# One x tile loaded earlier, masked scores in two tiles, and a new order of steps on five engines

## The chip, the cores and the metric

The kernel runs on all 8 cores of one Trainium2 chip. Each core computes one of the 8 batch entries, with its own copy of all weights, and the cores exchange nothing. The time is the device time of the slowest core, in microseconds (us). A core has TensorE (PE in the rows, with PEld for its weight loads), VectorE (DVE), ScalarE (ACT), GpSimd (POOL) and SyncE (SP), which here only issues DMAs. Each engine works through its own instructions in the order in which they are written.

## The reference

```python
def ffn(x, W_r, W_k, W_v, mu_r, mu_k):          # applied to layernorm(x), residual weight 0.5
    x_prev = shift x by one token (zeros first)
    xr = mu_r * x + (1 - mu_r) * x_prev
    xk = mu_k * x + (1 - mu_k) * x_prev
    return sigmoid(xr @ W_r.T) * (relu(xk @ W_k.T) ** 2 @ W_v.T)

def attn(x, W_Q, W_K, W_V, W_g_w, W_g_b, W_O, decay_log):     # applied to layernorm(x)
    q, k = elu(x @ W_Q.T) + 1, elu(x @ W_K.T) + 1;  v = x @ W_V.T      # 8 heads of 64
    gamma = sigmoid(decay_log)                                         # one per head
    for each token t:  S = gamma * S + k_t v_t^T;  z = gamma * z + k_t
                       y_t = (S^T q_t) / (z . q_t + 1e-6)
    return (y * sigmoid(x @ W_g_w.T + W_g_b)) @ W_O.T

x = x + 0.5 * ffn(layernorm(x));  x = x + attn(layernorm(x));  x = x + 0.5 * ffn(layernorm(x))
```

x is 8 x 1024 x 256 in float32, so a core holds 1024 tokens of 256 features.

## The kernel before

**Tiling.** The 1024 tokens are 4 groups of 256 (g) and 8 chunks of 128 (c). The first FFN has steps 0 to 3, one for each group; the second FFN has steps 4 to 7. Projections q, k and g (the gate) have two steps for each group, v has one for each chunk. The recurrence of the attention is done by chunks: `scores:c` multiplies q with k on TensorE into `ps_qk`, `masked:c` on VectorE multiplies that with the decay mask into `at`, `within:c` and `across:c` sum the outputs into `ps_num` from `at` and from the state `S`, `state:c` forms the new outer products, `s_add:n` on VectorE adds them to the decayed state `Sd`, which `s_decay:n` on GpSimd makes. There are two `s_add` and two `s_decay` for a chunk. `outputs:c` on VectorE divides and writes `y`. Most matrix products are made in three passes, high times high, high times low and low times high; so each operand X has a high part (`xth`, `mixh`, `ksh`, `yh`, `wh_*`, written by ScalarE) and a low part (`xtl`, `mixl`, `ksl`, `yl`, `wl_*`, written by VectorE or GpSimd). Steps 0 and 1 of the first FFN use the plain weights and need no parts.

**The start.** The x tile of step 0 is loaded in two halves (SyncE and ScalarE queues), normalised, and turned by TensorE (`turn:0`). `warm:n` are n products of a blank tile on TensorE whose result nobody reads; they stand between the first steps. The trace shows each as two instructions. Step 1 goes: x tile 1 arrives, `stats:1` and `moments:1` on VectorE, `rstd:1` on GpSimd, `norm:1` on ScalarE, `turn:1` on TensorE. `b_norm:0` on ScalarE and `b_turn:0` on TensorE start the attention.

**The order.** Five tables of text (PE_ORDER, ACT_ORDER, DVE_ORDER, POOL_ORDER, SP_ORDER) hold the order of the steps on each engine, and `for step, n in steps(PE_ORDER): does[step](*n)` and its like issue them. An engine that waits holds up all that stands behind in its table. Steps whose name ends on `_low`, and `residual`, `q_decay`, `k_decay`, may stand in VectorE's or in GpSimd's table; the same function is called with either engine.

**PSUM.** `ring` has four banks. TensorE's results take them in turn, by PE_ORDER, and a step may begin when the reader of the tile four places before it is done (`emptied`).

**Loads.** SyncE issues the loads of x and of the weights one after the other at the start; later it moves transposed blocks between partitions (`b_move`, `k_move`, `y_move`) in the order of SP_ORDER.

Of the kernel before, what the change touches and what calls it, by code (L numbers as in the profile page):

```python
# [58 lines left out]
mix_r:0b norm:2 mix_k:1 mix_r:1 ffn_out:0a ffn_out:0b stats:3 residual:0b moments:3 b_stats:0a b_stats:0b b_moments:0
gammas:0 norm:3 mix_k:2 mix_r:2 ffn_out:1 mix_k_low:2 residual:1 b_stats:1 first_low:0 b_moments:1 mix_k:3 mix_r:3  # L60
powers:0 w_low:k q_phi:0 mask:0 b_norm:1 mix_r_low:2 b_flip:1 q_phi:1 mix_k_low:3 k_phi:0 k_flip:0 ffn_out:2 k_phi:1
k_flip:1 b_stats:2 mask:1 b_moments:2 w_low:o q_decay:0 square_low:3 masked:0 k_phi:2 q_phi:2 s_add:0 b_flip:2 k_phi:3
s_add:1 outputs:0 ffn_out:3 y_flip:0 k_flip:2 masked:1 b_stats:3 b_moments:3 k_flip:3 q_phi:3 x_low:2 gated:0 s_add:2
s_add:3 b_flip:3 outputs:1 q_phi:4 masked:2 y_flip:1 k_phi:4 s_add:4 k_flip:4 k_phi:5 k_flip:5 s_add:5 outputs:2
q_phi:5 gated:1 b_residual:0 masked:3 q_phi:6 y_flip:2 s_add:6 s_add:7 k_phi:6 masked:4 outputs:3 b_residual:1 gated:2
s_add:8 stats:4 y_flip:3 moments:4 k_phi:7 masked:5 s_add:9 k_flip:6 k_flip:7 outputs:4 s_add:10 gated:3 y_flip:4
s_add:11 q_phi:7 b_residual:2 b_residual:3 mix_k:4 stats:5 mix_r:4 moments:5 outputs:5 masked:6 gated:4 y_flip:5
s_add:12 s_add:13 outputs:6 mix_k:5 mix_r:5 masked:7 gated:5 s_add:14 b_residual:4 y_low:5 gated:6 outputs:7
b_residual:5 stats:6 moments:6 gated:7a gated:7b mix_k_low:5 norm:6 y_low:7a b_residual:6 stats:7a b_residual:7
stats:7b mix_k:6 moments:7 mix_r:6 mix_k_low:6 norm:7a norm:7b mix_r_low:6 ffn_out:4 mix_k:7a mix_k:7b mix_r:7a  # L70
mix_r:7b ffn_out:5 mix_k_low:7b square_low:6 square:7a square:7b mix_r_low:7b square_low:7a ffn_out:6 residual:6
ffn_out:7a residual:7a ffn_out:7b residual:7b
# [3 lines left out]
mix_r_low:3 w_low:v residual:2 x_low:1 b_rstd:2 k_decay:0 q_decay:1 s_decay:1 residual:3 q_decay:2 k_decay:1 s_decay:2
b_rstd:3 s_decay:3 s_decay:4 y_low:0 k_decay:2 q_decay:3 s_decay:5 x_low:3 s_decay:6 k_decay:3 y_low:1 s_decay:7
q_decay:4 s_decay:8 k_decay:4 q_decay:5 s_decay:9 y_low:2 s_decay:10 k_decay:5 rstd:4 s_decay:11 y_low:3 s_decay:12
q_decay:6 q_decay:7 k_decay:6 rstd:5 k_decay:7 s_decay:13 mix_k_low:4 s_decay:14 y_low:4 mix_r_low:4 y_low:6 rstd:6
# [1177 lines left out]
```

## Time and profile before

| | before |
|---|---|
| profiled execution, slowest core to the end | 136.03 us |
| its span, first to last instruction | 134.2 us (cores: 133.2 to 134.2) |
| three other runs | 136.96, 152.74, 153.46 us (median 152.74) |
| TensorE busy | 128.4 us, 96% of the span |
| VectorE / ScalarE / GpSimd busy | 105.2 / 95.5 / 80.4 us |
| TensorE clock granted on the profiled core | 0.996 of full |

The profile is of one execution on one core, the slowest. A row of the timeline gives the start of a group of equal instructions, how long the group lasted, what it was, and in brackets how long the engine had stood idle and who ended that. Matmul rows overlap: what a group costs TensorE is the distance from its start to the start of the next row.

### The profile page before, as it was taken

How to read it: one execution, taken by the hardware profiler on the slowest of the kernel's cores; microseconds unless marked ns; L12 is line 12 of the kernel's file. 1: busy time of each engine (PE TensorE's matmuls, PEld its weight loads, DVE VectorE, ACT ScalarE, POOL GpSimd, SP SyncE). 2: the span in 40 equal slices, each digit the busy share in tenths (PEclk: the TensorE clock that was granted, in tenths of full speed). 3: DMA queues.
4: the chain of work that ended last, by engine and by line, in shares of the span. 5: the costliest groups of instructions: out<-in, count | busy, mean ns of one | idle time of the engine just before them, and what ended most of it. 6: DMA issues, size and time to landing. Idle time of an engine off the chain costs nothing.

```text
span 134.2 us, 4714 instructions; the slowest of 8 cores (133.2 to 134.2 us)
## 1 busy us (share of the span) xinstructions
PE 128.4 (96%) x1786; PEld 119.5 (89%) x1786; DVE 105.2 (78%) x242; ACT 95.5 (71%) x195; POOL 80.4 (60%) x113
## 2 busy tenths in 40 slices
PE   6998998999999999999999999999999999999990
PEld 6997886999998999879999898889979899999990
DVE  0558998999799669966899577985977898695783
ACT  3269989999969690599472625399699717889940
POOL 5239449540897931945854693668959433647730
PEclk9999999999999999999999999999999999999998
DMA  3999910000114102442321630154002000000224
GB/s 116 181 338 297 326 74 7 2 0 0 43 43 122 40 0 45 101 121 56 78 51 41 154 84 4 48 137 125 17 0 72 14 7 0 0 0 5 83 78 156
DMA packets 10679, 10.28 MB, mean 77 GB/s; under 512 B 1312, under 2 KB 9248, under 8 KB 10656
## 3 DMA queue, kind: packets, MB, share of 16 engines
q1 hardware_dynamic: 10368, 9.84, 26.5%
q8 instruction: 14, 0.23, 0.9%
q10 hardware_dynamic: 288, 0.14, 0.4%
q14 instruction: 9, 0.07, 0.2%
HBM read 4.47 MB, written 1.05 MB: 41 GB/s over the span
## 4 chain that ended last, share of the span: by engine, by line
PE 86%; ACT 7%; issue 2%; DVE 2%; ACTq 0%; DVEq 0%
PE ring L994 63%; PE ps_num L1018 4%; PE ps_num L1168 4%; PE ring L1190 3%; PE ring L1030 3%; PE ps_num L1140 3%; PE ps_qk L1130 3%; ACT mix_r L622 2%; PE ring L1059 1%; ACT xn_b L571 1%; ACT ksq L642 1%; ACT xn_f L571 1%; PE ring L1199 1%; ACT mix_k L622 1%; DVE fout L848 1%
## 5 line engine op out<-in xcount | busy, mean ns | idle before, releaser
L540 POOL TENSOR_TENSOR Sd<-S,power 128x260 f32<-128x260 f32 x14 | 9.1, 653 | 10.9 <-DVE S L915 10.9
L487 POOL TENSOR_TENSOR yl<-yg,yh 128x512 fp32r<-128x512 f32 (+1 forms) x7 | 8.5, 1211 | 8.7 <-ACT yh L723 4.0
L782 DVE BATCH_NORM_STATS2 bn<-X 128x6 f32<-128x256 f32 x24 | 9.0, 414 | 3.4 <-DMA X<-x 2.9
L529 POOL TENSOR_TENSOR rs<-ve,m_half 128x2 f32<-128x2 f32 x12 | 8.7, 722 | 3.4 <-DVE ve L792 2.5
L455 POOL TENSOR_TENSOR ksl<-ksq,ksh 128x512 fp32r<-128x512 f32 (+1 forms) x4 | 4.6, 1160 | 9.8 <-ACT ksh L658 5.4
L685 ACT ACTIVATE ex_q<-ring 128x512 f32<-128x512 f32 x8 | 4.8, 594 | 8.0 <-PE ring L994 8.0
L1018 PE MATMUL ps_num<-blank 128*128 128x128 f32 x54 | 9.2, 343 | 1.1 <-DVE blank L738 1.1
L915 DVE TENSOR_TENSOR S<-Sd,ring 128x260 f32<-128x260 f32 x14 | 5.8, 414 | 5.1 <-POOL Sd L540 3.4
L1018 PEld LDWEIGHTS ps_num<-blank 128*128 128x128 f32 x54 | 8.8, 254 | 1.1 <-DVE blank L738 1.1
L465 POOL TENSOR_TENSOR X<-X,fout 128x512 f32<-128x512 f32 (+1 forms) x5 | 6.0, 1192 | 6.0 <-DVE fout L848 3.0
L829 DVE SCALAR_TENSOR_TENSOR mix_k<-ring,small_sb,mix_k 128x256 f32<-128x256 f32 x16 | 7.0, 477 | 3.2 <-issue 1.6
L685 ACT ACTIVATE ex_k<-ring 128x512 f32<-128x512 f32 x8 | 4.8, 599 | 6.5 <-PE ring L994 5.7
L498 POOL TENSOR_TENSOR kd<-kt,dmask 128x512 f32<-128x512 f32 x8 | 8.5, 1060 | 1.5 <-PE ring L1190 1.5
L890 DVE STREAM_TRANSPOSE raw_<-phi_k 128x512 f32<-128x512 f32 x8 | 8.8, 1103 | 0.1
L479 POOL TENSOR_TENSOR qd<-phi_q,power 128x512 f32<-128x512 f32 x7 | 8.5, 1212 | 0.2 <-POOL qd L479 0.2
L702 ACT ACTIVATE gate<-ring,half_b 128x256 f32<-128x256 f32 x16 | 6.7, 474 | 2.6 <-PE ring L994 2.6
L876 DVE SCALAR_TENSOR_TENSOR phi_q<-ring,ex_q 128x512 f32<-128x512 f32 x8 | 5.5, 682 | 3.0 <-ACT ex_q L689 3.0
L876 DVE SCALAR_TENSOR_TENSOR phi_k<-ring,ex_k 128x512 f32<-128x512 f32 x8 | 5.4, 679 | 2.3 <-ACT ex_k L689 2.3
L622 ACT ACTIVATE mix_r<-xt,rest 128x256 f32<-128x256 f32 x16 | 7.2, 497 | 0.0
L829 DVE SCALAR_TENSOR_TENSOR mix_r<-ring,small_sb,mix_r 128x256 f32<-128x256 f32 x16 | 6.9, 475 | 0.3 <-issue 0.2
L1140 PE MATMUL ps_num<-vv,at 64*64 64x65 f32 x256 | 7.0, 220 | 0.0
L723 ACT ACTIVATE yh<-yg 128x512 fp32r<-128x512 f32 (+1 forms) x9 | 5.1, 577 | 2.6 <-issue 1.8
(155 smaller groups left out, 441.8 us busy)
## 6 DMA issues: line engine op xcount, KB each, us to landing
kt<-raw_ SPq DMA_DIRECT2D x16, 128.0 KB, 2.6
yt<-raw_ SPq DMA_DIRECT2D x24, 64.0 KB, 2.3
out<-X SPq DMA_DIRECT2D x8, 128.0 KB, 2.0
X<-x SPq DMA_DIRECT2D x3, 256.0 KB, 6.6
xn_f<-xn_f SPq DMA_DIRECT2D x12, 64.0 KB, 2.2
phi_k<-w_k SPq DMA_DIRECT2D x1, 512.0 KB, 7.5
phi_q<-w_q SPq DMA_DIRECT2D x1, 512.0 KB, 9.2
qd<-w_v SPq DMA_DIRECT2D x1, 512.0 KB, 10.2
```

The costliest lines, as they stand in the source:

```text
L479: eng.tensor_tensor(qd[g % 2][:, pairs, :].rearrange("p d (n t) -> p d n t", n=2 * Z), qk["q"][g % 2][:, pairs, :].rearrange("p d (n t) -> ...
L529: pool.tensor_tensor(rs[:, at_, :], ve[:, at_, :], m_half[:, :], ALU.pow).then_inc(s_rstd[key], 1)
L540: pool.tensor_tensor(Sd[:, :, :], S[n % STATES][:, :, :], power[:, :, HALF:HALF + 1].to_broadcast((P, PT, V1)), ALU.mult).then_inc(s_Sd, 1)
L622: last = act.activation(mix[m][j % 2][:, k, :], xt[:, k, g * GT:(g + 1) * GT], ACT.Copy, scale=share[:, k:k + 1])
L685: act.activation(ex[m][:, :, :], tile(m, i)[:, :].rearrange("p (d t) -> p d t", d=2), ACT.Relu, scale=-1.0).then_inc(s_neg[m], 1)
L782: last = dve.bn_stats(bn[:, at_, z, :], X[:, Z * g + z, :])
L829: last = dve.scalar_tensor_tensor(mix[m][j % 2][:, k, :], tile("turn", j)[:, k * GT:(k + 1) * GT], mu[:, k:k + 1], mix[m][j % 2][:, k, :], ...
L876: dve.scalar_tensor_tensor(qk[m][g % 2][:, 2 * d:2 * d + 2, :], tile(m, i)[:, :].rearrange("p (d t) -> p d t", d=2), 1.0, ex[m][:, :, :], ...
L890: dve.transpose(kf.rearrange("p (m d c) -> p m d c", m=BLOCKS, d=PT * Z)[:, :, 2 * h * Z:(2 * h + 2) * Z, :], qk["k"][g % 2][:, 2 * h:2 * ...
L994: return pe.matmul(out, *((weight, data) if weights_stay else (data, weight)), start=start, stop=stop)
L1018: pe.matmul(ps_num[:, 0, 0:P], blank[:, :], blank[:, :], start=True, stop=True)
L1140: return pe.matmul(num(d, e)[half_of(h), :], at[half_of(f), d, e, :], vv[c % 4][half_of(f), 2 * d + e, :], start=start, stop=stop)
```

## The change

Five things change, none of them in what is computed.

- SyncE issues the load of x tile 1 ahead of that of the weight fr.
- `at` has two tiles, chosen by the chunk's parity. `masked:c` waits for the products of chunk c - 2 to have been read, where it waited for those of chunk c - 1; `within` and `across` read the tile of their chunk. The memory for the second tile was there (it stages the weight o at the start).
- Steps change engine. From GpSimd to VectorE: `k_decay` 2, 4, 7; `mix_r_low` 3, 5 and the half 7a; `q_decay` 1, 3; `residual` 2, 5; `square_low` 5 and the half 7b; `w_low` fk and v; `y_low` 1, 3 and the half 7b. From VectorE to GpSimd: `square_low` 3 and the half 7a.
- All engines have a new order.
- SyncE issues `k_move:1` ahead of `y_move:0`.

```diff
             sp.dma_start(X[:, 0, :], x_d[0, :, 0, :]).then_inc(s_x0[0], 16)
             load_w("fk")
+            load_x(1)
             load_w("fr")
-            load_x(1)
             load_w("fv")
...
-        at = at_[:, 0, :].rearrange("p (d e t) -> p d e t", e=2, d=PT)
+        at = [at_[:, b, :].rearrange("p (d e t) -> p d e t", e=2, d=PT) for b in range(2)]
...
             def masked(c):
                 dve.wait_ge(s_qk, c + 1)
                 dve.wait_ge(s_mask, 2)
-                if c:
-                    dve.wait_ge(s_num, c)
-                else:
+                if c >= 2:
+                    dve.wait_ge(s_num, c - 1)
+                if c == 0:
                     dve.wait_ge(s_wl["o"], 1)
...
 POOL_ORDER = """
-rstd:0 w_low:fr rstd:1 rstd:2 w_low:fv w_low:fk residual:0a rstd:3 b_rstd:0 w_low:q w_low:g b_rstd:1 square_low:2
+rstd:0 rstd:1 w_low:fr rstd:2 residual:0a rstd:3 b_rstd:0 w_low:q w_low:g b_rstd:1 w_low:fv square_low:2 x_low:1
...
 ACT_ORDER = """
-w_high:fk rests:0 prev_k:0 w_high:fr turned:0 w_high:fv relu:0a prev_r:0 relu:0b norm:1 w_high:k turned:1 square:0b
+w_high:fk rests:0 prev_k:0 w_high:fr turned:0 prev_r:0 relu:0a relu:0b norm:1 w_high:k turned:1 square:0b prev_k:1
```

**VectorE at the start**, before, from the first normalisation (`xn_f` written from X) on; the rows with `bn` are `stats`, those with `mv` are `moments`, `mix_k` and `mix_r` are the token mixing of step 0:

```order
L797 TENSOR_SCALAR xn_f<-X,mv,rs 128x256 x2
L829 SCALAR_TENSOR_TENSOR mix_k<-ring,small_sb,mix_k 128x256 x2
L782 BN_STATS bn<-X 128x6 x2
L788 BN_AGGR mv<-bn 128x2 x2
L782 BN_STATS bn<-X 128x6 x2
L788 BN_AGGR mv<-bn 128x2 x2
L839 TENSOR_TENSOR ksq<-ring,ksq 128x256
L829 SCALAR_TENSOR_TENSOR mix_r<-ring,small_sb,mix_r 128x256 x2
```

The same place in the changed kernel:

```order
L797 TENSOR_SCALAR xn_f<-X,mv,rs 128x256 x2
L425 TENSOR_TENSOR wl_fk<-raw_,wh_fk 128x512
L782 BN_STATS bn<-X 128x6 x2
L829 SCALAR_TENSOR_TENSOR mix_k<-ring,small_sb,mix_k 128x256 x2
L788 BN_AGGR mv<-bn 128x2 x2
L782 BN_STATS bn<-X 128x6 x2
L829 SCALAR_TENSOR_TENSOR mix_r<-ring,small_sb,mix_r 128x256 x2
L788 BN_AGGR mv<-bn 128x2 x2
L839 TENSOR_TENSOR ksq<-ring,ksq 128x256
```

The low part of weight fk and the statistics of x tile 1 now stand ahead of `mix_k:0`.

**TensorE at chunk 6**, before: the turn of step 5 (line 1030) between `within:6` (line 1140) and `across:6` (lines 1168 and 1140), then `g:6`:

```order
L1130 MATMUL ps_qk<-phi_q,phi_k 64x64 x16
L1140 MATMUL ps_num<-vv,at 64x65 x8
L1030 MATMUL ring<-ident,xn_f 128x128 x4
L1168 MATMUL ps_num<-S,qd 64x65 x16
L1140 MATMUL ps_num<-vv,at 64x65 x8
L994 MATMUL ring<-xth,wh_g 128x256 x4
```

In the changed kernel:

```order
L1140 MATMUL ps_num<-vv,at 64x65 x8
L1130 MATMUL ps_qk<-phi_q,phi_k 64x64 x16
L1168 MATMUL ps_num<-S,qd 64x65 x16
L1140 MATMUL ps_num<-vv,at 64x65 x8
L1030 MATMUL ring<-ident,xn_f 128x128 x4
L994 MATMUL ring<-xth,wh_g 128x256 x4
```

The turn has moved behind `across:6`, next to the large products.

**VectorE at chunk 2**, before, with buffer numbers: `s_add:2` and `s_add:3` (S3, S0), `b_flip:3` (line 862), `outputs:1`, `q_phi:4`, `masked:2`:

```order
L915 TENSOR_TENSOR S3<-Sd,ring 128x260
L915 TENSOR_TENSOR S0<-Sd,ring 128x260
L862 STREAM_TRANSPOSE xn_f0<-xn_b 128x512
L922 TENSOR_SCALAR den<-ps_num 128x8
L924 RECIPROCAL rden<-den 128x16
L934 TENSOR_TENSOR y<-ps_num,rden 128x4x4x32
L876 SCALAR_TENSOR_TENSOR phi_q0<-ring,ex_q 128x512
L900 TENSOR_TENSOR at<-ps_qk,dmask 128x2x4x64
```

In the changed kernel:

```order
L900 TENSOR_TENSOR at<-ps_qk,dmask 128x2x4x64
L437 TENSOR_TENSOR xtl0<-xn_f1,xth0 128x4x4x32
L915 TENSOR_TENSOR S3<-Sd,ring 128x260
L862 STREAM_TRANSPOSE xn_f0<-xn_b 128x512
L498 TENSOR_TENSOR kd<-kt,dmask 128x512
L915 TENSOR_TENSOR S0<-Sd,ring 128x260
L876 SCALAR_TENSOR_TENSOR phi_q0<-ring,ex_q 128x512
L922 TENSOR_SCALAR den<-ps_num 128x8
```

`masked:2` is now ahead of `s_add:2` and of `outputs:1`, and `b_flip:3` and `k_decay:2` (line 498, from GpSimd) stand ahead of `s_add:3`.

## Rows read from the trace of the kernel before

**Rows 1.** The page: span, and TensorE's busy time, share, instructions.

```profile
span 134.2 us, 4714 instructions; the slowest of 8 cores (133.2 to 134.2 us)
PE 128.4 (96%) x1786; PEld 119.5 (89%) x1786; DVE 105.2 (78%) x242; ACT 95.5 (71%) x195; POOL 80.4 (60%) x113
```

**Rows 2.** Waits of TensorE: engine, line, waited for, us in total, times, longest.

```profile
PE ring L1030 <- ACT xn_b L571: 0.7, 1, 0.7
PE ring L1030 <- ACT xn_f L571: 0.5, 1, 0.5
PE ps_num L1168 <- issue: 0.2, 1, 0.2
PE ring L1030 <- DVE mix_r L829: 0.2, 1, 0.2
```

**Rows 3.** Timeline of TensorE, start: us, us lasted, engine, line, what, idle before.

```profile
10.70 1.72 PE L1018 MATMUL ps_num<-blank 128*128 128x128 f32 x14
12.88 0.63 PE L1030 MATMUL ring<-ident,xn_f 128*128 128x128 f32 x4 [0.46 <-ACT xn_f L571]
...
23.68 0.63 PE L1030 MATMUL ring<-ident,xn_b 128*128 128x128 f32 x4 [0.66 <-ACT xn_b L571]
```

**Rows 4.** Timeline of ScalarE, start.

```profile
9.74 0.62 ACT L565 ACTIVATE wh_fv<-raw_ 128x512 fp32r<-128x512 f32 x1
...
11.65 1.09 ACT L571 ACTIVATE xn_f<-X,nm,rs 128x256 f32<-128x256 f32 x2
```

**Rows 5.** Timeline of VectorE, start.

```profile
8.26 0.88 DVE L829 SCALAR_TENSOR_TENSOR mix_k<-ring,small_sb,mix_k 128x256 f32<-128x256 f32 x2 [1.49 <-ACT mix_k L624]
9.05 0.74 DVE L782 BATCH_NORM_STATS2 bn<-X 128x6 f32<-128x256 f32 x2
9.82 0.25 DVE L788 BATCH_NORM_AGGREGATE mv<-bn 128x2 f32<-128x6 f32 x2
...
12.77 2.37 DVE L797 TENSOR_SCALAR xn_f<-X,mv,rs 128x256 f32<-128x256 f32 x2 [0.38 <-ACT xn_f L571]
```

**Rows 6.** Timeline of GpSimd, start.

```profile
11.36 0.20 POOL L534 TENSOR_TENSOR nm<-minus,rs 128x2 f32<-128x2 f32 x1
...
12.43 1.27 POOL L425 TENSOR_TENSOR wl_fv<-raw_,wh_fv 128x512 fp32r<-128x512 f32 x1
13.67 1.32 POOL L425 TENSOR_TENSOR wl_fk<-raw_,wh_fk 128x512 fp32r<-128x512 f32 x1
```

**Rows 7.** Loads: x tiles 1 to 3 (ns of an issue, first and last), landing; weight fr.

```profile
L368 SPq DMA_DIRECT2D X<-x x3: 432/432/649, 2.1 to 5.2; - x3
...
DMA to landing us min/median/max: 6.0/6.6/10.6
...
raw_<-w_fr SPq DMA_DIRECT2D x1, 256.0 KB, 5.4
```

**Rows 8.** Timeline of TensorE: a turn among small products, and one among large.

```profile
99.85 0.66 PE L1030 MATMUL ring<-ident,xn_f 128*128 128x128 f32 x4
100.43 0.70 PE L1168 MATMUL ps_num<-S,qd 64*64 64x65 f32 x32
...
91.62 0.60 PE L1030 MATMUL ring<-ident,xn_f 128*128 128x128 f32 x4
91.98 0.73 PE L994 MATMUL ring<-wh_o,yh 128*128 128x256 f32 x4
```

**Rows 9.** Groups by line and form: busy us, mean ns, idle before them.

```profile
L900 DVE TENSOR_TENSOR at<-ps_qk,dmask 128x512 f32<-128x512 f32 x8 | 5.4, 675 | 0.0
L498 POOL TENSOR_TENSOR kd<-kt,dmask 128x512 f32<-128x512 f32 x8 | 8.5, 1060 | 1.5 <-PE ring L1190 1.5
L446 DVE TENSOR_TENSOR mixl_k<-mix_k,mixh_k 128x512 fp32r<-128x512 f32 (+1 forms) x5 | 3.3, 663 | 0.3 <-ACT mixh_k L632 0.2
```

**Rows 10.** Busy time in two stretches (PE, PEld, DVE, ACT, POOL).

```profile
24.00:60.00 36.00, 36.00 (x446) 34.15 (x447) 30.98 (x65) 28.88 (x58) 21.92 (x23) 1.00 0.19 46
60.00:90.00 30.00, 29.82 (x653) 27.12 (x645) 24.45 (x51) 17.50 (x36) 19.45 (x24) 1.00 0.29 71
```

More of the change, by code:

```diff
@@ L59 @@
[L59 to L72, printed above, removed]
+stats:0a stats:0b moments:0 norm:0a norm:0b w_low:fk stats:1 mix_k:0a mix_k:0b moments:1 stats:2 mix_r:0a mix_r:0b
@@ new lines @@
+moments:2 square:0a norm:2 w_low:k mix_k:1 mix_r:1 ffn_out:0a stats:3 ffn_out:0b moments:3 residual:0b b_stats:0a
+b_stats:0b b_moments:0 norm:3 mix_k:2 mix_r:2 gammas:0 ffn_out:1 mix_k_low:2 residual:1 b_stats:1 first_low:0
+b_moments:1 mix_k:3 mix_r:3 mask:0 b_norm:1 q_phi:0 mask:1 mix_r_low:2 b_flip:1 powers:0 mix_r_low:3 k_phi:0 k_flip:0
+q_phi:1 q_decay:0 k_phi:1 mix_k_low:3 ffn_out:2 k_flip:1 residual:2 w_low:o w_low:v b_stats:2 q_decay:1 masked:0
+q_phi:2 b_moments:2 k_phi:2 k_flip:2 k_phi:3 s_add:0 b_flip:2 ffn_out:3 s_add:1 k_flip:3 outputs:0 q_phi:3 b_stats:3
@@ new lines @@
+y_flip:0 masked:1 b_moments:3 q_decay:3 masked:2 x_low:2 s_add:2 b_flip:3 k_decay:2 s_add:3 q_phi:4 outputs:1 k_phi:4
+s_add:4 gated:0 y_flip:1 s_add:5 k_phi:5 masked:3 k_flip:4 q_phi:5 k_flip:5 outputs:2 b_residual:0 q_phi:6 gated:1
+s_add:6 y_flip:2 y_low:1 s_add:7 masked:4 k_phi:6 k_decay:4 outputs:3 b_residual:1 k_phi:7 gated:2 y_flip:3 s_add:8
+stats:4 s_add:9 moments:4 k_flip:6 k_flip:7 masked:5 s_add:10 outputs:4 gated:3 s_add:11 y_flip:4 y_low:3 q_phi:7
+b_residual:2 b_residual:3 mix_k:4 stats:5 mix_r:4 moments:5 masked:6 outputs:5 gated:4 s_add:12 y_flip:5 s_add:13
@@ new lines @@
+masked:7 outputs:6 k_decay:7 mix_k:5 mix_r:5 gated:5 s_add:14 b_residual:4 y_low:5 gated:6 outputs:7 b_residual:5
+stats:6 moments:6 gated:7a gated:7b mix_r_low:5 norm:6 y_low:7a y_low:7b b_residual:6 mix_k_low:5 stats:7a
+b_residual:7 stats:7b mix_k:6 moments:7 mix_r:6 norm:7a norm:7b square_low:5 mix_r_low:6 ffn_out:4 mix_k_low:6
+mix_k:7a mix_k:7b mix_r:7a mix_r:7b ffn_out:5 mix_k_low:7b residual:5 mix_r_low:7a square_low:6 square:7a mix_r_low:7b
+square:7b ffn_out:6 square_low:7b residual:6 ffn_out:7a residual:7a ffn_out:7b residual:7b
@@ L73 @@
 """
 POOL_ORDER = """
-rstd:0 w_low:fr rstd:1 rstd:2 w_low:fv w_low:fk residual:0a rstd:3 b_rstd:0 w_low:q w_low:g b_rstd:1 square_low:2
[L76 to L79, printed above, removed]
@@ L81 @@
+mix_r_low:4 y_low:6 rstd:6 square_low:4 rstd:7 residual:4 mix_k_low:7a square_low:7a
 """
 SP_ORDER = """
-b_move:1 k_move:0 b_move:2 y_move:0 k_move:1 b_move:3 y_move:1 k_move:2 y_move:2 y_move:3 k_move:3 y_move:4 y_move:5
+b_move:1 k_move:0 b_move:2 k_move:1 y_move:0 b_move:3 y_move:1 k_move:2 y_move:2 y_move:3 k_move:3 y_move:4 y_move:5
 """
```

43 lines of the change are left out of this document (22 added, 21 removed).

## The prediction

> **What bounds the kernel now.** First the page's table of busy times: TensorE is busy for 128.4 of 134.2 us, VectorE for 105.2, GpSimd for 80.4 [rows 1]. A busy share is an average, so next the waits of TensorE: apart from 1.1 us at the very start there are four, 0.7 for ScalarE's `xn_b` (`b_norm:0`), 0.5 for its `xn_f` (`norm:1`), 0.2 for `mix_r` and 0.2 marked "issue" [rows 2]. The timeline places them. The first three lie before 24 us [rows 3]; from 24 to 60 us TensorE shows 36.00 us busy of 36.00, and from 60 to 90 us 29.82 of 30.00 [rows 10]. So from 24 us to its last product TensorE sets the pace and nobody makes it wait. An edit can gain in three ways only: shorten the waits of the first 24 us, save TensorE itself time, or remove the one wait of 0.2. All of them together are below 2 us. It can lose in one way that has no such lid: the change gives VectorE more to do, and any step that comes late to TensorE is added to the end.
>
> **x tile 1 earlier, and the short cut to `turn:1`.** Before, `turn:1` began at 12.88 after an idle 0.46, held by `norm:1`, which ran on ScalarE from 11.65 to 12.74; the blank products ahead of it ended at 12.42 (10.70 + 1.72) [rows 3, 4]. Behind `norm:1` stands this chain: VectorE wrote `mix_k:0` until 9.14, then the statistics (0.74) and moments (0.25) of tile 1 until 10.07; GpSimd had `nm` at 11.56, 1.49 later [rows 5, 6]. In the changed kernel the statistics stand ahead of `mix_k:0`, in the 1.49 us for which VectorE had stood idle there [rows 5]. They need the tile. Of the three tiles from that line the quickest took 6.0 us to land; tile 1 was issued at 2.1, one issue of 0.43 behind fr, which took 5.4 [rows 7]. With the places exchanged I take tile 1 to land when fr did, at 2.1 - 0.43 + 5.4 = 7.1. The idle stretch runs from 6.77 to 8.26 (8.26 - 1.49). Into it go the low part of fk, 512 columns of subtraction at the 0.66 of its nearest row [rows 9], and 0.74 of statistics: 6.77 + 0.66 + 0.74 = 8.17. It fits with 0.1 to spare. If the tile lands at its old 8.1 instead, `mix_k:0` is 0.6 late, and that is an upper end.
>
> Then the moments follow `mix_k:0` at once, until about 9.3, and 1.49 later, at 10.8, `nm` is there, 0.76 earlier. ScalarE no longer has `w_high:fv` (9.74, 0.62) in front of `norm:1` [rows 4], whose place in the queue moves from 11.65 to about 11.1. So ScalarE decides, `norm:1` ends at 12.2, and `turn:1` can follow at 12.34. The blank products end at 12.42: from there TensorE is not waiting any more. Gain **0.46 us**, all of that wait, and no more than it.
>
> Who is late next? `mix_r:1` held `turn:2` for 0.2 and `b_norm:0` held `b_turn:0` for 0.7 [rows 2]. Both hang on ScalarE steps that follow `turn:1` and `ffn_k:1` in unchanged order, so they shift by the same 0.46 and their waits stay. VectorE gets `w_low:k` (1024 columns, two 0.66) ahead of `mix_k:1`; against that `norm:2` becomes shorter. It took 2.37 us, three times the 0.74 of its like, while GpSimd ran the low parts of fv and fk from 12.43 to 14.99 [rows 5, 6], and both of these are gone from there. 2.37 - 0.74 = 1.6 covers the 1.3. If it did not, the 0.46 would be lost at `turn:2`.
>
> **`at` in two tiles.** VectorE stood idle for 0.0 us ahead of the eight `masked` [rows 9]: the wait for the older chunk cost nothing where it stood, so removing it alone is worth 0. It only lets the new order put `masked:2` and `masked:5` ahead of the outputs of the chunk before.
>
> **TensorE's order.** The products are the same, and their sum is not changed by order, except where full-size and 64-row products meet. A turn among small products took 0.58 to the next start (99.85 to 100.43), one among large ones 0.36 (91.62 to 91.98) [rows 8]. I count the stretches of small products (`scores`, `within`, `across`, `state`) in the two tables: 16 before, 15 now, since `turn:5` moved out of chunk 6. Gain 0.58 - 0.36 = **0.22**. `state:4` now runs well ahead of `across:4`, with `v:5` and `v:6` between, so the "issue" wait of 0.2 [rows 2], which stood in front of `across:4` just as `s_add:8` ended, goes too: **0.2**.
>
> **Steps moved to VectorE.** 17 steps come and 2 go. Priced by width at 0.66 for 512 columns [rows 9]: 12 whole and 3 half ones, `w_low:fk` one and `w_low:v` two, are 16.5 units, less 1.5 that go: 15 x 0.66 = 9.9 us. No row shows `k_decay` on VectorE: below, its price is that of a subtraction of the same width, 0.66, above, its 1.06 on GpSimd [rows 9]; three of them add at most 1.2, and I take 0.66, since all other steps that run on both are faster on VectorE. Of the 9.9 the stretch 24 to 60 us gets `mix_r_low:3`, `q_decay:1`, `residual:2`, `q_decay:3` and `w_low:v` (six units), less `w_low:k` (two) and `square_low:3`: +2.0. From 60 to 90 come `k_decay:2` and 4 and `y_low:1` and 3: +2.6. VectorE was busy 30.98 of 36 and 24.45 of 30 [rows 10], so it would be at 33.0 and 27.1. It still fits, with 3 us left in each, if its waits shrink to make room.
>
> The tightest place I find is chunk 2. `state:2` on TensorE needs `kd` and, for its bank, `s_add:3`. Both now stand on VectorE behind `b_flip:3`, which needs ScalarE's `b_norm:3`. Following those steps from their old places I get `s_add:3` done between 63.7 and 64.4, the spread being `k_decay`'s price and ScalarE's order, against 63.8 when TensorE arrives: a wait of 0 to 0.6. `within:3` needs the end of `outputs:2`, behind two `k_flip`, and meets it with no slack that I can vouch for: 0 to 0.5. I take **0.3** for both together.
>
> **The sum.** -0.46 - 0.22 - 0.2 + 0.3 = -0.58. The profiled execution took 136.03 (span 134.2 and 1.8 around it), so the changed kernel takes **135.5 us** and its span 133.6. The median of the runs shown is 152.74, 16.7 higher; of those three one, 136.96, is near the profiled execution, and no row of this profile holds what the other two spent. The forecast is for an execution like the profiled one. A difference below about 2%, 2.7 us, cannot be told from no change.
>
> **Rivals.**
> *The start gives nothing.* Tile 1 lands no earlier, or `mix_r:1` comes later behind `w_low:k`. For it: a margin of 0.1 us, and eight cores that load at once. Then -0.22 - 0.2 + 0.3: 135.9; with `mix_k:0` late by the 0.6, 136.5.
>
> *The new order doesn't hold its small slacks.* Six more places look like `state:2`, with 0.1 to 0.5 us between a producer and TensorE. If each misses by 0.3, 1.8 us come on top: 137.3. For it: VectorE reaches 92% from 24 to 60 us, and before, with its 5.0 us idle there, TensorE never waited. Against it: those 5 us of idleness show that most steps were ready early.
>
> *VectorE becomes the bound: slower.* Its idle time of 5.0 and 5.5 us in the two stretches was waiting for ScalarE, GpSimd and TensorE. If these waits stay as they are, the added work lengthens the stretches by 2.0 and 2.6. 136.03 + 4.6 - 0.88 = 139.8 us. It passes the 2.7 as soon as VectorE's waits shrink by less than 1.0 us in all. GpSimd makes it likelier: `norm:2` lasted 2.37 beside its subtractions [rows 5, 6]; a moved step that meets a GpSimd step could take 1.06 for 0.66, and ten such meetings are 4 us more on VectorE. The Trainium skill (SBUF — State Buffer, section Who interferes with whom) says that a VectorE instruction with two SBUF inputs contends with a GpSimd instruction that reads SBUF, and that the later one "fully blocks". By that rule the moved subtractions, all with two SBUF inputs, are the kind that collides, while the PSUM readers they stand among are not; the trace agrees where `norm:2` stood beside two GpSimd subtractions. Against it: GpSimd loses 17 such steps and gets 2, so there is less to collide with.
>
> *A larger gain, over 2%.* It needs 2.7 us, and TensorE's waits in all are 1.5 plus 1.1 at the start. I see no mechanism.
>
> **How the numbers follow.** Forecast (134.6 to 136.0) 0.58; nothing at the start 0.15; missed slacks 0.17; VectorE as the bound 0.08; unseen gain 0.02. The range takes in all but the last two: from 134.4 (136.03 less 0.46, 0.22, 0.2, the 0.2 at `turn:2` and 0.55 of the 0.7 at `b_turn:0`, no new wait) to 138.2 (six missed slacks at 0.45). Faster by over 2%: 0.02; slower: 0.09; within: 0.89.
>
> **What will show it.** `turn:1` starts at about 12.45 with no wait, and `b_turn:0` at 23.2. `mix_k:0` starts at 8.3. `norm:2` lasts 0.75. TensorE's waits after 24 us are 0.3 or less in all, the turn of step 5 takes 0.36. VectorE is busy for 112 to 116 us. I am wrong if TensorE shows waits on `S`, `kd`, `y` or `phi` above 1 us together, or if `mix_k:0` waits for a load.

## The result and the profile after

| | before | after |
|---|---|---|
| profiled execution | 136.03 us | 139.61 us |
| its span (eight cores) | 134.2 (133.2 to 134.2) | 137.8 (135.2 to 137.8) |
| lowest and highest of 8 runs | 136.96, 153.46 | 139.61, 152.33 |
| TensorE / VectorE / GpSimd busy | 128.4 / 105.2 / 80.4 | 129.6 / 114.4 / 61.7 |

The ratio after to before is **1.0276, interval 1.0205 to 1.0347**: slower, where 135.5 us and no measurable change were forecast. The runs of 150 us and more, which both kernels have, are disturbed ones and are left out of it.

The page of the changed kernel, as in [rows 1]:

```profile
span 137.8 us, 4714 instructions; the slowest of 8 cores (135.2 to 137.8 us)
PE 129.6 (94%) x1786; PEld 120.9 (88%) x1786; DVE 114.4 (83%) x257; ACT 95.9 (70%) x195; POOL 61.7 (45%) x98
```

Next the waits of TensorE, as in [rows 2]:

```profile
PE ring L994 <- DVE xtl L853: 2.3, 1, 2.3
PE ps_num L1018 <- DVE blank L738: 1.1, 1, 1.1
PE ring L1030 <- ACT xn_b L571: 0.7, 1, 0.7
PE ring L1030 <- ACT xn_f L571: 0.5, 1, 0.5
PE ps_num L1168 <- issue: 0.3, 1, 0.3
PE ring L1030 <- DVE mix_r L829: 0.2, 1, 0.2
```

Four are old, and the "issue" wait on line 1168 has changed its place (see TensorE's order below). One is new: 2.3 us for `xtl`, the low part of the turned x that `first_low:0` writes (line 853). All eight cores show it, at 2.2 or 2.3. TensorE's timeline there, in the kernel before:

```profile
26.48 0.64 PE L994 MATMUL ring<-xth,wl_q 128*128 128x256 f32 x4
26.96 0.63 PE L994 MATMUL ring<-xtl,wh_q 128*128 128x256 f32 x4
```

and in the changed kernel:

```profile
26.30 0.63 PE L994 MATMUL ring<-xth,wl_q 128*128 128x256 f32 x4
29.20 0.74 PE L994 MATMUL ring<-xtl,wh_q 128*128 128x256 f32 x4 [2.27 <-DVE xtl L853]
...
30.25 0.70 PE L994 MATMUL ring<-xth,wl_g 128*128 128x256 f32 x4
30.74 1.06 PE L994 MATMUL ring<-xtl,wh_g 128*128 128x256 f32 x4
31.60 1.05 PE L994 MATMUL ring<-xth,wh_g 128*128 128x256 f32 x4
...
34.13 0.64 PE L994 MATMUL ring<-xth,wh_k 128*128 128x256 f32 x4
```

Read the distances between starts: 0.47 to 0.49 for four products at full speed, but 0.82 to 0.86 in each of the four steps from 30.74 to 34.13. That is a second loss, set off by the first. The windows of the same core (busy time of PE, PEld, DVE, ACT, POOL, then the granted clock, DMA share, GB/s) name it, and answer to [rows 10]:

```profile
24.00:60.00 36.00, 33.73 (x378) 32.52 (x377) 31.42 (x62) 26.08 (x49) 14.89 (x17) 0.95 0.13 31
...
26.30:29.20 2.90, 0.63 (x6) 0.43 (x4) 2.87 (x6) 1.63 (x4) 0.92 (x1) 1.00 0.00 0
30.70:34.10 3.40, 3.40 (x18) 3.40 (x17) 3.40 (x14) 2.79 (x6) 0.00 (x0) 0.50 0.00 0
```

The clock was at its upper level (2.4 GHz) while TensorE stood idle, and at the lower (1.2 GHz) for 3.4 us soon after it was back at work. Only cores 2, 3 and 5 show a fall there (0.50, 0.54, 0.67 in that window), the other five 1.00; and the three have the longest spans of the eight, 137.3 to 137.8 against 135.2 to 136.4.

**Adding up.** From the second to the third pass of `q:0` it is 0.48 us before (26.48 to 26.96) and 2.90 after (26.30 to 29.20): 2.42 lost. The first distance behind the wait is 0.58 in place of 0.47: 0.1. The slow stretch holds four distances, 3.39 in all, where full clock would need four times 0.475: 1.5. That makes 4.0. This core had been 0.18 ahead when it reached the second pass (26.30 against 26.48), so the step behind `g:1` is late by 3.85 (`q:1` at 30.28 before, `k:0` at 34.13 after). The last group of products is late by 3.60 (130.56 to 134.16), as the span is; so some 0.25 came back further on.

**Where xtl was late.** Rows of VectorE and GpSimd in the kernel before, on its profiled core:

```profile
19.91 0.17 DVE L743 TENSOR_SCALAR gammas<-gammas 128x12 f32<-128x12 f32 x1
...
24.07 0.69 DVE L446 TENSOR_TENSOR mixl_k<-mix_k,mixh_k 128x512 fp32r<-128x512 f32 x1 [0.21 <-ACT mixh_k L632]
24.68 0.68 DVE L465 TENSOR_TENSOR X<-X,fout 128x512 f32<-128x512 f32 x1
24.98 2.64 POOL L425 TENSOR_TENSOR wl_g<-gate,wh_g 128x1024 fp32r<-128x1024 f32 x1 [1.37 <-ACT wh_g L565]
```

and of the changed kernel:

```profile
21.11 2.36 POOL L425 TENSOR_TENSOR wl_q<-phi_q,wh_q 128x1024 fp32r<-128x1024 f32 x1
22.43 1.07 DVE L743 TENSOR_SCALAR gammas<-gammas 128x12 f32<-128x12 f32 x1
24.25 0.69 DVE L446 TENSOR_TENSOR mixl_k<-mix_k,mixh_k 128x512 fp32r<-128x512 f32 x1
24.82 2.40 POOL L425 TENSOR_TENSOR wl_g<-gate,wh_g 128x1024 fp32r<-128x1024 f32 x1 [1.35 <-ACT wh_g L565]
24.86 2.91 DVE L465 TENSOR_TENSOR X<-X,fout 128x512 f32<-128x512 f32 x1
28.47 0.67 DVE L853 TENSOR_TENSOR xtl<-ring,xth 128x512 fp32r<-128x512 f32 x1
```

`residual:1` (line 465) and `w_low:g` (GpSimd's line 425) did not run side by side. Before, VectorE was first: `residual:1` took 0.68, and GpSimd's step stretched from 2.40 to 2.64. After, GpSimd was first: it took its 2.40, and `residual:1` lasted 2.91, until 0.55 past GpSimd's end. Neither step has changed its engine or its neighbours. What had changed stands above: `gammas:0`, 12 columns, moved in VectorE's table from ahead of `norm:3` to behind `mix_r:2`. There it met `w_low:q` and lasted 1.07 in place of 0.17, ending at 23.50 as `w_low:q` did (21.11 + 2.36 = 23.47). So one shut-out made VectorE late by a few tenths, and the second followed it. Experiments 1, 4 and 5 show how far the first is its cause.

**The start**, ScalarE's timeline of the changed kernel:

```profile
8.97 0.63 ACT L565 ACTIVATE wh_fr<-raw_ 128x512 fp32r<-128x512 f32 x1 [0.94 <-DMA raw_<-w_fr]
...
11.46 1.08 ACT L571 ACTIVATE xn_f<-X,nm,rs 128x256 f32<-128x256 f32 x2
```

and VectorE's, which answers to [rows 5]:

```profile
7.33 0.75 DVE L782 BATCH_NORM_STATS2 bn<-X 128x6 f32<-128x256 f32 x2 [0.43 <-DMA X<-x]
8.06 0.87 DVE L829 SCALAR_TENSOR_TENSOR mix_k<-ring,small_sb,mix_k 128x256 f32<-128x256 f32 x2
...
13.46 0.73 DVE L797 TENSOR_SCALAR xn_f<-X,mv,rs 128x256 f32<-128x256 f32 x2 [0.87 <-POOL rs L529]
```

The tile was in time, and `mix_k:0` started 0.2 earlier than before. But fr, issued behind the tile, held up ScalarE: its `w_high:fr` (line 565) waited 0.94 for the load, `norm:1` started at 11.46 (11.65 before [rows 4]), and `turn:1` kept its wait of 0.46. This is the profiled core. On the seven others `turn:1` no longer waited for `norm:1`, while before all eight had shown the 0.5. How late fr lands differs from core to core, and the time is that of the slowest.

How much the start gained can be told on each core from ScalarE's step for `mix_k:0` (line 624), ahead of which the change moves nothing on ScalarE and TensorE, to `b_turn:0` on TensorE. That took 16.30 to 16.50 us on the eight cores before. After, it took 15.86 to 15.98 on four of them (0, 3, 6, 7), where the gain of some 0.46 is there; 16.33 on the profiled core and 16.51 on core 5; and 16.66 and 16.64 on cores 1 and 4. On these two `stats:1` stood waiting for the tile (0.72 and 0.75 us, until 7.52), `mix_k:0` came late, and TensorE waited 0.3 and 0.5 for it.

### The profile page after: what moved, and what is told of

The parts are those of the page before. It is cut to its first block, busy times and chain, and to the rows that moved or that the text cites. A ratio compares the mean times of both kernels' runs of the same rounds, so it can differ in the third digit from the quotient of the medians.

```text
span 137.8 us, 4714 instructions; the slowest of 8 cores (135.2 to 137.8 us)
## 1 busy us (share of the span) xinstructions
PE 129.6 (94%) x1786; PEld 120.9 (88%) x1786; DVE 114.4 (83%) x257; ACT 95.9 (70%) x195; POOL 61.7 (45%) x98
## 4 chain that ended last, share of the span: by engine, by line
PE 77%; DVE 7%; ACT 5%; DMA 5%; issue 3%; SPq 1%; ACTq 0%; DVEq 0%
PE ring L994 61%; DMA raw_<-w_fr 5%; PE ps_num L1168 3%; PE ring L1190 3%; PE ps_qk L1130 3%; PE ps_num L1140 3%; DVE X L465 3%; PE ring L1030 2%; ACT mix_r L622 1%; PE ring L1059 1%; DVE fout L848 1%; DVE mix_r L829 1%; ACT ksq L642 1%; PE ring L1199 1%; DVE gammas L743 1%
## 5 line engine op out<-in xcount | busy, mean ns | idle before, releaser
L479 POOL TENSOR_TENSOR qd<-phi_q,power 128x512 f32<-128x512 f32 x5 | 6.4, 1271 | 3.2 <-DVE phi_q L876 2.7
L994 PE MATMUL ring<-xtl,wh_q 128*128 128x256 f32 x32 | 5.2, 284 | 2.3 <-DVE xtl L853 2.3
L498 POOL TENSOR_TENSOR kd<-kt,dmask 128x512 f32<-128x512 f32 x5 | 5.3, 1066 | 3.9 <-DMA kt<-raw_ 3.9
L527 POOL TENSOR_TENSOR ve<-mv,ln_eps 128x2 f32<-128x2 f32 x10 | 2.4, 242 | 10.3 <-DVE mv L788 10.3
L900 DVE TENSOR_TENSOR at<-ps_qk,dmask 128x512 f32<-128x512 f32 x8 | 5.4, 676 | 1.8 <-PE ps_qk L1130 1.7
L465 POOL TENSOR_TENSOR X<-X,fout 128x512 f32<-128x512 f32 (+1 forms) x3 | 3.6, 1216 | 7.1 <-DVE fout L848 4.0
```

The lines of the kernel that those rows point to most:

```text
L465: eng.tensor_tensor(X[:, chunks, :], X[:, chunks, :], fout[j % 2][:, z, :], ALU.add).then_inc(s_res, worth(half))
L994: return pe.matmul(out, *((weight, data) if weights_stay else (data, weight)), start=start, stop=stop)
```

## The experiments

Fourteen runs, of thirteen kernels. "Lead" below is by how much `w_low:g` started before `mix_k_low:2`, the VectorE step ahead of `residual:1`, was over: 24.25 + 0.69 - 24.82 = 0.12 in the changed kernel, -0.22 before.

**1. gammas_back.** The changed kernel with one step put back.

```diff
-b_stats:0b b_moments:0 norm:3 mix_k:2 mix_r:2 gammas:0 ffn_out:1 mix_k_low:2 residual:1
+b_stats:0b b_moments:0 gammas:0 norm:3 mix_k:2 mix_r:2 ffn_out:1 mix_k_low:2 residual:1
```

> The changed kernel with one step moved: gammas:0 on VectorE stands ahead of norm:3, where it stood in the kernel before, instead of behind mix_r:2. Theory of the collision: in the changed kernel residual:1 on VectorE starts 0.04 us behind w_low:g on GpSimd and lasts 2.91 us for 0.68, since both read the SBUF; gammas:0 is what made it late, as it itself lasted 1.07 us for 0.17 beside w_low:q. Moved back, residual:1 starts 0.2 to 0.4 us ahead of w_low:g, lasts 0.68, w_low:g lasts 2.64 for 2.40, TensorE's wait of 2.3 us for xtl is gone and its clock stays at full speed after it: span 133.3 to 133.9, time 135.0 to 136.0, so some 4 us below the changed kernel. Theory of the overloaded VectorE: nine units of work more are the cause, one small step moved changes nothing: time 139 to 141, the wait for xtl stays above 2 us.

135.81 us, ratio **0.9975 (0.9956 to 0.9994)**. Its profiled core:

```profile
24.29 0.68 DVE L465 TENSOR_TENSOR X<-X,fout 128x512 f32<-128x512 f32 x1
24.60 2.64 POOL L425 TENSOR_TENSOR wl_g<-gate,wh_g 128x1024 fp32r<-128x1024 f32 x1 [1.39 <-ACT wh_g L565]
```

The loss is gone, with all the added work still on VectorE. So an overloaded VectorE is not the cause. **gammas_back_again** repeated it:

> The changed kernel with gammas:0 back ahead of norm:3, once more, beside the two others: 0.995 to 0.9995 as before. If it comes out at 1.000 or above, the gain of 0.25% seen first is not to be relied on.

0.9976 (0.9943 to 1.0010): the same middle, not told from 1 by itself.

**2. first_low_ahead.** The changed kernel, `first_low:0` ahead of `residual:1`.

```diff
-mix_r:2 gammas:0 ffn_out:1 mix_k_low:2 residual:1 b_stats:1 first_low:0
+mix_r:2 gammas:0 ffn_out:1 mix_k_low:2 first_low:0 residual:1 b_stats:1
```

> The changed kernel with first_low:0 (which writes the xtl that TensorE waits for) ahead of residual:1 and b_stats:1 on VectorE. Theory of the collision: the collision stays, residual:1 still lasts over 2 us beside w_low:g, but it no longer stands between TensorE and xtl; first_low:0 reads PSUM and one SBUF tile and lasts its 0.67 while w_low:g runs. The wait of TensorE for xtl goes. residual:1 ends near 27.8 us, 1.1 us later at most for what follows it, and TensorE waits there for less than 1 us: time 135.2 to 136.8. Theory of the overloaded VectorE: what follows is pushed back by as much as first_low gained, TensorE waits as long in all: time 138.5 or more.

137.56 us, 1.0111 (1.0084 to 1.0138). VectorE and GpSimd:

```profile
25.24 2.41 POOL L425 TENSOR_TENSOR wl_g<-gate,wh_g 128x1024 fp32r<-128x1024 f32 x1 [1.35 <-ACT wh_g L565]
25.67 0.69 DVE L853 TENSOR_TENSOR xtl<-ring,xth 128x512 fp32r<-128x512 f32 x1 [0.32 <-ACT xth L676]
26.28 1.91 DVE L465 TENSOR_TENSOR X<-X,fout 128x512 f32<-128x512 f32 x1
```

`first_low:0`, which reads one operand from PSUM, ran at its full 0.69 in the middle of `w_low:g`; `residual:1`, with both in SBUF, was shut out again. Now what stood behind it paid: TensorE waited 1.6 for `mix_r` in place of 2.3 for `xtl`. That is more than the "less than 1 us" expected, so the time missed the 135.2 to 136.8 forecast from the collision, and it also missed the 138.5 or more of the overloaded VectorE.

**3. blanks_in_wait.** The changed kernel, nine blank products ahead of the third pass of `q:0`.

> The changed kernel with 9 products of the blank tile on TensorE ahead of the third pass of q:0, which is the pass that waits for xtl. They take 9 x 0.246 = 2.2 us, as long as the wait. Theory that the clock is a cost of its own, set off by the idle stretch: xtl comes as late as before and no time is won by the wait, but the granted clock stays at full speed behind it on all eight cores, where in the changed kernel three cores of eight fell to 0.50 for 3.4 us: the slowest core's span falls from 137.8 to 136.0 to 136.6, time 137.8 to 138.4. Rival: the fall of the clock has nothing to do with the stretch in which TensorE stood idle: some cores still show 0.5 for some us, time 139.5 to 141.

138.72 us, 1.0181 (1.0147 to 1.0215), granted clock 0.996 to 1.0 on every core. `residual:1` took 2.91 as before. With TensorE kept busy the clock didn't fall: of the 2.8% some 1% was the clock's, 1.8% the lateness. The time is 0.3 above the range expected; the slowest core here, 136.9, also waited 1.1 us for `norm:1` at the start.

**4. Moving gammas:0 alone.** The kernel before with `gammas:0` behind `mix_r:2` (**gammas_late_alone**), then with a write of 128 columns ahead of `residual:1` (**gammas_late_and_pause**), then of 384 (**longer_pause**).

```diff
+            def pause(_):
+                dve.memset(y[:, 0:P], 0.0)          # 3 * P in the longer one
...
-gammas:0 norm:3 mix_k:2 mix_r:2 ffn_out:1 mix_k_low:2 residual:1
+norm:3 mix_k:2 mix_r:2 gammas:0 ffn_out:1 mix_k_low:2 pause:0 residual:1
```

> The kernel before with one step moved: gammas:0 on VectorE stands behind mix_r:2, as in the changed kernel. Nothing else of the change is in it. Theory of the collision: gammas:0 meets w_low:q and lasts about 1 us, residual:1 comes behind w_low:g and lasts 2.9 us, TensorE waits 1.5 to 2.5 us for xtl and on some cores its clock falls: time 138 to 141 against 136 to 137. If residual:1 still starts ahead of w_low:g, there is no loss, 136 to 137, and the margin tells by how much. Theory of the overloaded VectorE: no change, 136 to 137, with residual:1 at 0.68.

> The kernel before with gammas:0 behind mix_r:2, and besides a VectorE write of 128 columns of y (a memset, some 0.15 us, result not used) ahead of residual:1. Without that write residual:1 started 0.06 us ahead of w_low:g of GpSimd (24.65 against 24.71) and took 0.68 us. Theory of the start order: now it starts some 0.1 us behind it, takes about 2.9 us, first_low:0 ends some 2.2 us late, TensorE waits 2.0 to 2.4 us for xtl before the third pass of q:0, and the run takes 138 to 141 us, with a granted clock of 0.5 behind the wait on some cores. Rival, it needs the new order of the steps around it (or the earlier x tile): residual:1 stays at 0.7 to 0.9 us and the time at 136 to 137 us.

> The kernel before with gammas:0 behind mix_r:2, and the VectorE write ahead of residual:1 widened from 128 to 384 columns. With 128 columns it moved residual:1 only to 24.83, 0.07 us behind w_low:g at 24.76, and residual:1 kept its 0.63 us. In the changed kernel, where it took 2.91, w_low:g began 0.12 us before the end of the VectorE step ahead of residual:1 (mix_k_low:2); with the short write 0.01 before it. Theory: what counts is who finds the way free when VectorE's last two-input step is over; a write is no such step, so with some 0.3 us of it w_low:g gets in first, residual:1 starts at about 25.1, lasts until w_low:g is over, 2.6 to 2.9 us, TensorE waits 2.0 to 2.6 us for xtl, and the run takes 138 to 141 us. Rival, the new order of the other steps is needed for it: residual:1 stays at 0.7, no wait for xtl, 136.2 to 136.8 us.

Ratios 1.0003 (0.9963 to 1.0044), 1.0015 (0.9989 to 1.0042) and 0.9999 (0.9969 to 1.0029): no loss in any. The first came out by the second branch of its expectation, `residual:1` still ahead; the two with a write missed. VectorE and GpSimd in gammas_late_alone:

```profile
24.05 0.68 DVE L446 TENSOR_TENSOR mixl_k<-mix_k,mixh_k 128x512 fp32r<-128x512 f32 x1
24.65 0.68 DVE L465 TENSOR_TENSOR X<-X,fout 128x512 f32<-128x512 f32 x1
24.71 2.90 POOL L425 TENSOR_TENSOR wl_g<-gate,wh_g 128x1024 fp32r<-128x1024 f32 x1 [1.45 <-ACT wh_g L565]
```

The late `gammas:0` alone moved the lead from -0.22 to 0.02, which is 0.24 of the 0.34 by which the changed kernel differs. With gammas_back this says that its place is needed for the loss and is not enough for it. The missing 0.10 is seen in the rows of GpSimd: behind the end of `w_low:q`, `mix_k_low:2` ends 1.46 later here and 1.47 later in the changed kernel, but `w_low:g` starts 1.45 later here and 1.35 later there. Which of the other edits took that 0.10 away was not tried.

The longer write, VectorE and GpSimd:

```profile
24.29 0.68 DVE L446 TENSOR_TENSOR mixl_k<-mix_k,mixh_k 128x512 fp32r<-128x512 f32 x1
24.98 3.19 POOL L425 TENSOR_TENSOR wl_g<-gate,wh_g 128x1024 fp32r<-128x1024 f32 x1 [1.47 <-ACT wh_g L565]
25.01 0.38 DVE L965 MEMSET y<- 128x384 f32 x1
25.30 0.63 DVE L465 TENSOR_TENSOR X<-X,fout 128x512 f32<-128x512 f32 x1
```

`w_low:g` started 0.03 ahead of the write and 0.32 ahead of `residual:1`, and yet was held until `residual:1` was nearly over: 24.98 + 3.19 - 2.40 = 25.77, against its end at 25.93. The order of the starts alone doesn't decide. In these three the lead was 0.02, 0.01 and -0.01, and `w_low:g` took 2.90, 2.95 and 3.19: the wider the write, the longer it was held.

**5. pause_one_earlier.** The same write of 384 columns, one place earlier.

```diff
-gammas:0 ffn_out:1 mix_k_low:2 pause:0 residual:1
+gammas:0 ffn_out:1 pause:0 mix_k_low:2 residual:1
```

> The kernel before with gammas:0 behind mix_r:2 and the same VectorE write of 384 columns, now one place earlier: ahead of mix_k_low:2 in place of ahead of residual:1. The write took 0.38 us there and moved its follower by 0.3. New theory: GpSimd gets in at the end of a VectorE step, if w_low:g has by then been started for some 0.1 us; a write holds the way as well as a subtraction. mix_k_low:2 should now run from about 24.4 to 25.1, w_low:g starts at about 24.7, in the middle of it, and takes 2.40 or up to 2.8 us; residual:1, next on VectorE, is shut out until it is over, 2.4 to 2.9 us; TensorE waits 2.0 to 2.6 us for xtl; the run takes 138 to 141 us. Rival, which the run with the longer pause left standing (the flip needs the new order of the other steps, or the new loads): residual:1 takes 0.7 us, TensorE waits at most 0.3 for xtl, 136.2 to 136.8 us.

140.21 us, **1.0292 (1.0266 to 1.0318)**: the whole loss of the change, in the kernel before, with the old loads, the old engines and one tile of scores, from one small step in another place and one added. TensorE waited 2.4 or 2.5 for `xtl` on all cores; seven of the eight show a mean clock of 0.982 to 0.988, one 1.0, and that one has the shortest span (136.8, the others 137.6 to 138.4). VectorE and GpSimd:

```profile
24.34 0.38 DVE L965 MEMSET y<- 128x384 f32 x1
24.64 0.63 DVE L446 TENSOR_TENSOR mixl_k<-mix_k,mixh_k 128x512 fp32r<-128x512 f32 x1
24.91 2.60 POOL L425 TENSOR_TENSOR wl_g<-gate,wh_g 128x1024 fp32r<-128x1024 f32 x1 [1.46 <-ACT wh_g L565]
25.18 2.87 DVE L465 TENSOR_TENSOR X<-X,fout 128x512 f32<-128x512 f32 x1
```

The lead is 0.36. `w_low:g` was held up by 0.20 only (2.60 - 2.40), that is until `mix_k_low:2` was nearly over, and took the way ahead of `residual:1`.

**6. g_low_behind_residual.** The changed kernel, `gammas:0` still late, but `w_low:g` waits for `residual:1`.

```diff
         def w_low(eng, n):
+            if n == "g":
+                eng.wait_ge(s_res, done(1, None))
```

> The changed kernel as it is, gammas:0 late too, but w_low:g on GpSimd waits until residual:1 is done. Theory of the collision: residual:1 takes 0.7 us, w_low:g starts at about 25.5 and takes 2.40, xtl is there some 2.1 us earlier, no clock of 0.5, and the ratio is 0.997 to 1.001. Rival, the late gammas:0 or the new work on VectorE costs something by itself: ratio 1.004 or more, with the collision gone from the trace.

137.29 us, 1.0037 (1.0005 to 1.0070). The collision is gone on all cores (`residual:1` 0.68, `w_low:g` 2.41, the longest wait for `xtl` 0.3), and seven cores have spans of 133.4 to 134.0. The eighth, core 0, has 135.7 and sets the time: its waits are at the start, 1.2 for `norm:1`, 1.1 for `mix_r:1`, 0.8 for the first normalisation. On core 0 `w_high:fr` had waited 1.73 for its load. So the collision accounts for the loss of seven cores, and what remains in this trace is one core whose load was late. The ratio misses the 0.997 to 1.001 expected and lies next to the rival's 1.004, so the total alone doesn't exclude a small cost of the late `gammas:0` itself; the waits named stand ahead of that step.

**7. The parts of the start.** The kernel before with only the two loads exchanged (**swap_loads_alone**), and with only the second tile of scores (**two_tiles_alone**).

> The kernel before with the load of x tile 1 issued ahead of that of fr, nothing else. The prediction's reading: the tile lands 1 us earlier and turn:1 starts earlier by up to 0.46 us; the time falls by 0.3 to 0.5 us, ratio 0.997. Theory now: fr lands 0.7 to 1.0 us later, ScalarE's w_high:fr, ahead of turned:0 in its table, waits for it, and prev_r:0, relu and norm:1 move back with it, so turn:1 starts no earlier (12.7 to 13.1); and as VectorE's table still has mix_k:0 ahead of stats:1, the earlier tile is of no use. The time is the same within 0.3 us or longer by up to 0.5, ratio 1.000 to 1.004.

> The kernel before with two tiles of masked scores, nothing else. VectorE stood idle for 0.0 us ahead of masked, so both theories expect the same time within 0.2 us, ratio 0.999 to 1.001. If the wait for the older chunk did cost something, the ratio falls to 0.997 or below.

1.0028 (1.0004 to 1.0051) and 0.9982 (0.9948 to 1.0016). The second tile alone is worth nothing that can be told, as forecast. The exchange alone costs: all cores waited at `turn:1`, for 0.5 to 1.7 us. Core 0's ScalarE and GpSimd:

```profile
9.09 0.63 ACT L565 ACTIVATE wh_fr<-raw_ 128x512 fp32r<-128x512 f32 x1 [1.22 <-DMA raw_<-w_fr]
9.80 1.27 POOL L425 TENSOR_TENSOR wl_fr<-raw_,wh_fr 128x512 fp32r<-128x512 f32 x1 [4.07 <-ACT wh_fr L565]
...
12.23 0.19 POOL L534 TENSOR_TENSOR nm<-minus,rs 128x2 f32<-128x2 f32 x1
12.52 1.09 ACT L571 ACTIVATE xn_f<-X,nm,rs 128x256 f32<-128x256 f32 x2 [0.20 <-POOL nm L534]
```

fr feeds two queues in which the path to `turn:1` stands behind it. Three more kernels start from gammas_back. **gammas_back_old_loads** takes the old order of loads. **gammas_back_fr_later** moves `w_high:fr` behind `norm:1` and `w_low:fr` behind `rstd:2`. **fr_low_behind_k** leaves `w_high:fr` and lets `w_low:fr`, behind `rstd:2`, wait until VectorE has done `w_low:k`.

> The changed kernel with gammas:0 back ahead of norm:3, and the loads in the order of before (fr ahead of x tile 1). Of the prediction's start: stats:1, now ahead of mix_k:0 on VectorE, then waits for the tile and mix_k:0 comes up to 0.6 us late: ratio 1.001 to 1.004 against 0.9975 with the new order of loads. Rival: the order of the loads is worth nothing, what the earlier tile gives the later fr takes back; ratio 0.996 to 0.999.

> The changed kernel with gammas:0 back ahead of norm:3, and with w_high:fr on ScalarE moved behind norm:1 and w_low:fr on GpSimd behind rstd:2. With gammas:0 alone the ratio was 0.9975. Theory (the later landing of fr held up ScalarE's queue): turned:0 starts some 0.5 us earlier, norm:1 at about 10.9, turn:1 waits 0 to 0.1 us in place of 0.46, and the time falls by another 0.3 to 0.5 us: ratio 0.993 to 0.995. Rival (another wait takes its place, mix_r:1 or b_norm:0, or residual:1 falls behind w_low:g again): ratio 0.997 to 1.00, or 1.02 in the last case, with the xtl wait in the trace.

> The changed kernel with gammas:0 back ahead of norm:3, and w_low:fr on GpSimd moved behind rstd:2 and made to wait until VectorE has done w_low:k, so that it meets neither norm:2 nor w_low:k. With gammas:0 alone turn:2 waited 0.2 to 0.8 us for mix_r:1, since rstd:2 came behind w_low:fr. Theory: norm:2 starts some 0.6 us earlier, the wait for mix_r:1 falls to 0.1 or 0.2 on all cores; the slowest core gains 0.1 to 0.5 us, ratio 0.994 to 0.997. Rival: the slowest core is set by something else (its own late load), ratio 0.997 to 0.999.

0.9999 (0.9974 to 1.0024), 1.0023 (0.9993 to 1.0052), 1.0012 (0.9974 to 1.0050). All three miss what was expected and the rival beside it, though the intervals are as wide as the effects looked for. With the old loads five cores waited 0.6 to 1.0 for `mix_k:0`, one 0.4, as the upper end of the prediction had it. With fr later in the queues `turn:1` started without a wait, at 12.65 on the profiled core, but `turn:2` then waited 0.9 to 1.3 on all cores for `mix_r:1`. In the third, seven of the eight had the wait for `mix_r:1` at 0.2, the point of the edit, but three cores waited 0.9 to 1.3 for `norm:1` again: `w_high:fr` had its load only between 9.26 and 9.96 there, and between 7.87 and 8.34 on the five others. None of the three came out better than gammas_back. Whether the new order of loads is worth anything beside the new order of steps (0.9975 with it, 0.9999 without) these intervals don't tell.

## Why the prediction was wrong

**The step that failed** is the term +0.3, "tight places". It was looked for where TensorE meets a moved step (`state:2`, `within:3`), and nothing was put down for a step that doesn't move but stands beside another engine's. It measured +4.0 in this trace: 2.4 for `residual:1` behind `w_low:g`, 0.1 for the first group behind the wait, 1.5 for the clock, for which the sum had no term. The places that I named cost nothing: there is no wait on `kd`, `S`, `y` or `phi`.

**The rival on VectorE met the number by luck.** Its 139.8 us is added up from two stretches that grow by 2.0 and 2.6 because VectorE's waits stay, and that didn't happen: VectorE was busy for 114.4 us as forecast, 2.2 of it shut out in `residual:1`, and gammas_back has the same work on VectorE at 135.81 us. Only beside its sum did it tell of a VectorE step that meets a GpSimd step. It looked for that among the moved steps, ten meetings of 0.4; what happened is one of 2.2 between two steps that weren't moved, and its argument against (GpSimd loses 17 steps) is no argument against one. Its example, `norm:2`, reads one tile (X) and two columns of scalars, so it isn't of the kind with two SBUF inputs that the rule cited there speaks of. By the Trainium skill (SBUF — State Buffer, section SBUF: two separate sides) the shared port pair goes to whichever starts first, for its whole instruction, and the other fully blocks. The rows agree on blocks: 2.91 and 2.87 for 0.68. They differ on "first": in longer_pause `w_low:g` was the first in the records and was blocked.

**What I could have read.** [rows 5, 6] showed the collision at `norm:2`, and the rows of the kernel before show `residual:1` ahead of `w_low:g` by 0.30 us: a margin on the path of TensorE, to be held against anything put ahead of it. `gammas:0` was put there. The text of the prediction doesn't name that step.

**x tile 1.** On the profiled core: `stats:1` at 7.33 (7.1 forecast for the landing), `mix_k:0` at 8.06 (8.3 forecast), `norm:2` at 0.73 (0.75), as said. But its `turn:1` waited as before: I took only `w_high:fv` out of ScalarE's queue and didn't move fr's landing back, though fr had been put behind the tile. `b_turn:0` at 23.52 is 0.16 earlier than before, and this is no gain of the change: `turn:0`, ahead of all of it, was already 0.25 earlier (6.34 against 6.59). The gain of 0.46 is there on four cores of eight. On two, `mix_k:0` was held up by the load of the tile, which the prediction had named as a sign of being wrong.

**TensorE's order.** The changed kernel's rows:

```profile
104.21 0.66 PE L1030 MATMUL ring<-ident,xn_f 128*128 128x128 f32 x4
104.63 0.72 PE L994 MATMUL ring<-xth,wh_g 128*128 128x256 f32 x4
...
110.62 0.70 PE L1168 MATMUL ps_num<-S,qd 64*64 64x65 f32 x32 [0.28 <-issue]
```

The turn took 0.42, not 0.36: 0.16 gained of 0.22. The "issue" wait of 0.2 ahead of `across:4` went, and one of 0.28 came ahead of `across:7`: nothing gained of 0.2.

**Steps moved to VectorE.** `kd` on VectorE, between 0.66 and 1.06 in the prediction, cost 0.67, and the idle time ahead of the `masked` steps is no longer 0.0, answering to [rows 9]:

```profile
L900 DVE TENSOR_TENSOR at<-ps_qk,dmask 128x512 f32<-128x512 f32 x8 | 5.4, 676 | 1.8 <-PE ps_qk L1130 1.7
...
L498 DVE TENSOR_TENSOR kd<-kt,dmask 128x512 f32<-128x512 f32 x3 | 2.0, 672 | 0.0
```

VectorE had the room that the prediction gave it: in gammas_back, where the collision is missing, the rest of the change takes off 0.25% or 0.34 us, where 0.58 was forecast.

**What stays open.** At the end of `mix_k_low:2` GpSimd took the way with leads of 0.12 and 0.36, and in first_low_ahead and blanks_in_wait, where the lead was 0.11; with 0.02 and less VectorE kept it. Over all cores of all traces in which `w_low:g` doesn't wait for `residual:1` the split is clean: 0.11 to 0.38 on the 32 where GpSimd took it, -0.24 to 0.03 on the 88 where VectorE did. But in longer_pause GpSimd had been started for 0.41 us when the write ended (25.39), and VectorE kept the way from the write into `residual:1`. Why a write passes it on otherwise than a subtraction was not tried.

## What to carry to other kernels

Beside the waits, look for pairs of steps on VectorE and GpSimd that overlap, both with two SBUF operands, and note how far each is from changing places: here 0.3 us of margin stood before 2.2 us of loss, and the later place of a step of 12 columns used up most of it. When an order of steps is changed, check that margin wherever the path of the bounding engine runs through such a pair, and when a load is moved ahead of another, follow the one put behind through every queue in which it is waited for.
